# Attention with an FFN on one core: row rounding moved to GpSimd, the diagonal mask moved from TensorE into VectorE's maxima, 28 places for probabilities, and a new order of steps

### What is the reference?

```
xn  = layernorm(x)                            # x: 2048 tokens x 256, bf16
q, k, v = xn@Wq+bq, xn@Wk+bk, xn@Wv+bv        # 16 query heads, 4 key heads, 16 wide; rope on q and k
att = softmax(where(causal, q@k.T / 4, min))  # 2048 x 2048 for each of 16 heads, in f32, then bf16
ctx = (att @ v) @ Wo
moe = sum over the top 2 of 8 experts of share * ((silu(xn@w_gate) * (xn@w_up)) @ w_down)   # inner 176, f32
sh  = ((silu(xn@sw_gate) * (xn@sw_up)) @ sw_down) * sigmoid(xn@shared_gate_w)               # inner 704, f32
out = x + ctx + moe + sh
```

### Which lines change?

- The step `high` (rounding a tile's hidden rows) goes from ScalarE to GpSimd; `split_low` (the remainders of the shared weights, at the start) goes from VectorE to GpSimd; GpSimd's zeroing of the second half of `k_z` becomes eight steps placed among its others.
- The 256 matrix products that add the mask in the first pass are gone. For the 256 units on the diagonal VectorE's reduction becomes one instruction that adds a mask of 512 columns, writes the sum back to the bank and keeps its maximum.
- From block 6 on there are 28 places for probabilities in place of 12 (the rest lie over `x_t` and `x_in`, free by then), and `values` takes four key tiles at once in place of two. The epilogue's buffers move to half of `k_z`, `cmat` has three places in place of four.
- The order strings of all five engines are replaced.

```diff
@@ -38,8 +38,11 @@
 M_BANKS, E_BANKS, GU_BANKS = 2, 2, 2
 P_RING = 12
 AT_ONCE = 2
+
+DEEP_FROM, DEEP_RING, DEEP_AT_ONCE = 6, 28, 4
 WIDE_FROM = 13
 QTE_RING = 4
+C_RING = 3
 STAGE = 4
 F_RING = 3
 PIECES_GU, PIECES_DN = 4, 2
...
@@ -117,9 +120,26 @@
     return sum(key_tiles(n) for n in range(b)) + j + 1
 
 
+def at_once(b):
+    return DEEP_AT_ONCE if b >= DEEP_FROM else AT_ONCE
+
+
 def pair(b, j):
 
-    return range(j, j + AT_ONCE)
+    return range(j, j + at_once(b))
+
+
+DEEP_TILE = sum(key_tiles(b) for b in range(DEEP_FROM))
+
+
+def p_place(tile):
+
+    return tile % (P_RING // GROUP) if tile < DEEP_TILE else (tile - DEEP_TILE) % (DEEP_RING // GROUP)
+
+
+def p_last(tile):
+
+    return max((m for m in range(tile) if p_place(m) == p_place(tile)), default=None)
 
 
 def in_gate_bank(step, n):
...
@@ -137,64 +157,64 @@
         "o": "turn_out", "g": "gate", "u": "up", "d": "down", "r": "rest", "k": "rank", "t": "turn_x",
         "l": "lift", "w": "project"},
     "dve": {"a": "stats", "n": "norm", "x": "store_xt", "v": "vstore", "l": "logit", "b": "gates", "r": "rope",
-        "k": "route", "h": "split_low", "s": "silu", "y": "mix", "z": "resid", "f": "final_dve"},
+        "k": "route", "s": "silu", "y": "mix", "z": "resid", "f": "final_dve"},
     "act": {"a": "root", "b": "sub", "c": "evac", "x": "xround", "t": "tanh_b", "k": "softmax", "h": "split",
-        "i": "take_e", "e": "exp", "o": "out", "j": "take_x", "g": "tanh", "u": "copy_u", "s": "high",
-        "d": "chunk_out", "l": "lifted", "w": "at"},
+        "i": "take_e", "e": "exp", "o": "out", "j": "take_x", "g": "tanh", "u": "copy_u", "d": "chunk_out",
+        "l": "lifted", "w": "at"},
...
+            if j % at_once(b) == 0:
                 values.append(("values", b, j))
     tiles = [(c, t) for c in range(CHUNKS) for t in range(tiles_of(c))]
...
+        "split_low": ("pool", [("split_low", n) for n in range(PIECES_GU + PIECES_DN)]),
         "raw_e": ("sp", [("raw_e", e) for e in range(E)]), "take_e": ("act", [("take_e", e) for e in range(E)]),
...
+        "high": ("pool", [("high", *s) for s in tiles]), "low": ("pool", [("low", *s) for s in tiles]),
         "down": ("pe", [("down", *s) for s in tiles]),
...
@@ -433,19 +454,28 @@
 
 
         y_places = [flat.rearrange("p (r c) -> p r c", c=TOP * HID) for flat in (
-            x_t[:, 1, :].bitcast(F32),
             *(w[:, :, :].rearrange("p k n -> p (k n)").bitcast(F32)[:, 0:KT * WS_COLS // 512 * 512] for w in ws_gu),
             *(w[:, :, :].rearrange("p t n -> p (t n)").bitcast(F32) for w in ws_dn))]
         y_got = [flat[:, n, :] for flat in y_places for n in range(flat.shape[1])]
         assert len(y_got) >= NT
-        spare = x_in[:, :, :].rearrange("p n c -> p (n c)")
+        spare = k_z[:, 0, :, :].rearrange("p h t -> p (h t)")
         x_ep = spare[:, 0:2 * TPB * HID].rearrange("p (r n c) -> p r n c", r=2, n=TPB)
         at_b = spare[:, 2 * TPB * HID:4 * TPB * HID].rearrange("p (r n c) -> p r n c", r=2, n=TPB)
-        o_t = x_t[:, 0, :].rearrange("p (r k t) -> p r k t", r=2, k=KT)
+        o_t = spare[:, 4 * TPB * HID:4 * TPB * HID + 2 * KT * BLK].rearrange("p (r k t) -> p r k t", r=2, k=KT)
 
         flat_o_bank = ps_o[:, :].bitcast(BF16)
         bank_gu = [ps_gu[:, n, :, :].rearrange("p a b -> p (a b)") for n in range(GU_BANKS)]
         flat_d = ps_d[:, :, :].rearrange("p a b -> p (a b)")
+
+        p_places = [flat.rearrange("p (r c) -> p r c", c=BLK) for flat in (
+            prob[:, :, :].rearrange("p r c -> p (r c)"), x_t[:, :, :].rearrange("p k t -> p (k t)"),
+            x_in[:, :, :].rearrange("p n c -> p (n c)")[:, 0:2 * GROUP * BLK])]
+        p_tiles = [flat[:, n:n + GROUP, :] for flat in p_places for n in range(0, flat.shape[1], GROUP)]
+        assert len(p_tiles) == DEEP_RING // GROUP
+
+        def p_tile(b, j):
+
+            return p_tiles[p_place(keys_through(b, j) - 1)]
 
...
                     cols = slice(n * E_ALL // E_PARTS, (n + 1) * E_ALL // E_PARTS)
                     nc.gpsimd.tensor_tensor(we[e % 2][:, 1, cols], raw_e[:, cols], we[e % 2][:, 0, cols].bitcast(F32),
                                             ALU.subtract).then_inc(s_low_e, 1)
+                if step[0] == "split_low":
+                    n = step[1]
+                    after(pool, s_split, ("split", n))
+                    nc.gpsimd.tensor_tensor(part(1, n), landing[n], part(0, n).bitcast(F32),
+                                            ALU.subtract).then_inc(s_split_low, 1)
+                if step[0] == "zero":
+                    n = step[1]
+                    if n == 0:
+
+                        after(pool, s_stats, ("stats", NB - 1))
+                    cols = slice(n * T // ZERO_PIECES, (n + 1) * T // ZERO_PIECES)
+                    nc.gpsimd.memset(k_z[:, 1, :, cols].bitcast(F32), 0.0).then_inc(s_zero, 1)
                 if step[0] == "negate":
                     b = step[1]
                     after(pool, s_fold, ("fold", b))
-                    if b >= QTE_RING:
-                        pool.wait_ge(m_free, m_no[("join", b - QTE_RING)] + 1)
+                    if b >= C_RING:
+                        pool.wait_ge(m_free, m_no[("join", b - C_RING)] + 1)
                     if b == 0:
                         pool.wait_ge(s_zero, 2)
-                    rows = cmat[:, b % QTE_RING, :, :].rearrange("p t (h r) -> p t h r", h=GROUP)
+                    rows = cmat[:, b % C_RING, :, :].rearrange("p t (h r) -> p t h r", h=GROUP)
                     nc.gpsimd.tensor_copy(rows[:, :, :, NEG_ROW], negc[:, b % 2, :, :]).then_inc(c_high, 1)
                     pool.wait_ge(c_high, b + 1)
...
                     after(pool, e_exp, ("exp", b, j, GROUP - 1))
-                    slot = nth[("exp", b, j, 0)] % P_RING
-                    square = prob[:, slot:slot + GROUP, off:off + P]
+                    square = p_tile(b, j)[:, :, off:off + P]
                     nc.gpsimd.affine_select(out=square, in_=square, pattern=[[0, GROUP], [1, P]],
                                             compare_op=ALU.is_ge, fill=0.0, base=0,
...
                                             ALU.mult).then_inc(h_ok, 1)
+                if step[0] == "high":
+                    n = nth[step]
+                    after(pool, h_ok, ("hidden", *step[1:]))
+                    if n >= F_RING:
+                        pool.wait_ge(dn_done, n - F_RING + 1)
+                    rows = slice(0, rows_of(*step[1:]))
+                    nc.gpsimd.tensor_copy(h_hi[rows, n % F_RING, :], h_sb[rows, n % 2, :]).then_inc(hi_ok, 1)
                 if step[0] == "low":
                     n = nth[step]
...
                     after(act, e_full, ("escore", b, j, h))
-                    if n >= P_RING:
-                        act.wait_ge(pv_done, (n - P_RING) // GROUP + 1)
-                    nc.scalar.activation(prob[:, n % P_RING, off:], e_bank(step)[:, off:],
+                    if h == 0 and p_last(n // GROUP) is not None:
+                        act.wait_ge(pv_done, p_last(n // GROUP) + 1)
+                    if h == 0 and n // GROUP == DEEP_TILE:
+
+                        act.wait_ge(s_scatter, 16 * TOP * NT)
+                        after(act, s_proj, ("proj", NB - 1, 2 * KINDS + 1))
+                    nc.scalar.activation(p_tile(b, j)[:, h, off:], e_bank(step)[:, off:],
                                          ACT.Exp, scale=SCALE).then_inc(e_exp, 1)
                 if step[0] == "out":
...
                     nc.scalar.copy(u_sb[rows, n % 2, :], up).then_inc(u_ok, 1)
-                if step[0] == "high":
-                    n = nth[step]
-                    after(act, h_ok, ("hidden", *step[1:]))
-                    if n >= F_RING:
-                        act.wait_ge(dn_done, n - F_RING + 1)
-                    rows = slice(0, rows_of(*step[1:]))
...
                                                 ALU.subtract).then_inc(s_wr, 1)
-                if step[0] == "split_low":
-                    n = step[1]
-                    after(dve, s_split, ("split", n))
-                    nc.vector.tensor_tensor(part(1, n), landing[n], part(0, n).bitcast(F32),
-                                            ALU.subtract).then_inc(s_split_low, 1)
                 if step[0] == "store_xt":
                     b = step[1]
...
                     dve.wait_ge(m_full, slot + 1)
-                    nc.vector.tensor_reduce(mx[:, i % TPB, h, kb:kb + 1], ps_m[:, slot % M_BANKS, 0:width(i, kb)],
-                                            AX.X, ALU.max).then_inc(m_free, 1)
+                    made, largest = ps_m[:, slot % M_BANKS, 0:width(i, kb)], mx[:, i % TPB, h, kb:kb + 1]
+                    if kb == BLOCKS[b][1]:
+
+                        if slot == m_no[("max", 0, 0, 0, 0)]:
+                            dve.wait_ge(s_const, 48)
+                        nc.vector.tensor_tensor_reduce(made, made, mask_m[:, BLK - width(i, kb):BLK], 1.0, NEG, ALU.add,
```

(93 more changed lines are left out.)

45 lines of the change are left out of this document (4 added, 41 removed), and 1 row of the table LETTERS.

### What does the profiler show before the change?

How to read it: one execution, slowest core, us unless ns; L and a number is a source line. 1 busy time by engine, 2 the same in 40 slices (tenths; PEclk the granted TensorE clock), 3 DMA queues, 4 the chain that set the end, 5 groups by cost and what they waited for, 6 DMA issues and landing times.

```text
span 565.2 us, 11932 instructions
## 1 busy us (share of the span) xinstructions
PE 519.9 (92%) x3738; PEld 317.2 (56%) x3738; DVE 482.7 (85%) x1012; ACT 466.6 (83%) x1082; POOL 306.5 (54%) x419
## 2 busy tenths in 40 slices
PE   0889999999999999999999999999999999989870
PEld 0447888755465555556665666565555555654340
DVE  8988989988999989998889999888898866655794
ACT  3885654888788889897988889998999999989981
POOL 6023477567868578724355666174355734745343
PEclk9989999999999999999999999999999999999996
DMA  8411406404540452563245552438337345432544
GB/s 258 130 42 35 120 2 212 145 2 155 172 146 20 154 168 73 145 214 104 95 151 196 186 188 82 172 121 195 114 122 239 110 156 178 154 137 82 189 142 130
DMA packets 36287, 76.80 MB, mean 136 GB/s; under 512 B 11392, under 2 KB 25728, under 8 KB 32080
## 3 DMA queue, kind: packets, MB, share of 16 engines
q1 hardware_dynamic: 32992, 67.89, 37.2%
q0 software_dynamic: 3232, 8.15, 4.2%
HBM read 53.45 MB, written 25.07 MB: 139 GB/s over the span
## 4 chain that ended last, share of the span: by engine, by line
PE 66%; DVE 13%; ACT 8%; DMA 6%; issue 5%; SPq 0%; POOL 0%; POOLq 0%; ACTq 0%; DVEq 0%
PE ps_m L1253 18%; PE ps_e L1275 16%; PE ps_gu L1330 11%; PE ps_d L1350 8%; DMA we<-scr_w 6%; PE ps_o L1293 5%; ACT prob L845 5%; DVE mx L1083 3%; DVE y_all L1140 3%; PE ps_m L1256 2%; PE ps_gu L1205 2%; PE ps_m L1302 1%; ACT y_all L812 1%; DVE stats L948 1%; PE ps_gu L1217 1%
## 5 line engine op out<-in xcount | busy, mean ns | idle before, releaser
L1083 DVE TENSOR_REDUCE mx<-ps_m 128x1 f32<-128x512 f32 (+3 forms) x640 | 362.9, 605 | 53.6 <-PE ps_m L1256 26.5
L845 ACT ACTIVATE prob<-ps_e 128x512 bf16<-128x512 f32 (+3 forms) x592 | 298.9, 545 | 38.8 <-PE ps_e L1275 33.9
L1253 PE MATMUL ps_m<-k_z,q_st 128*128 128x512 bf16 (+3 forms) x640 | 220.2, 353 | 1.2 <-DVE mx L1083 1.0
L1275 PE MATMUL ps_e<-qte,k_z 128*128 128x512 bf16 (+3 forms) x592 | 196.7, 352 | 2.5 <-ACT prob L845 0.8
L754 POOL TENSOR_TENSOR work<-u_sb,work 128x256 f32<-128x256 f32 x94 | 68.6, 731 | 91.1 <-DVE work L1128 88.9
L1253 PEld LDWEIGHTS ps_m<-k_z,q_st 128*128 128x128 bf16 x640 | 61.4, 96 | 69.6 <-DVE mx L1083 45.6
L1275 PEld LDWEIGHTS ps_e<-qte,k_z 128*128 128x128 bf16 x592 | 56.2, 97 | 63.4 <-ACT prob L845 43.1
L767 POOL TENSOR_TENSOR h_lo<-work,h_hi 128x256 fp32r<-128x256 f32 x63 | 46.4, 738 | 40.1 <-ACT h_hi L881 39.9
L1330 PE MATMUL ps_gu<-x_r,ws_gu 128*128 128x256 f32 x352 | 67.2, 315 | 0.1
L1330 PE MATMUL ps_gu<-x_c,we 128*128 128x256 f32 x276 | 55.9, 317 | 4.1 <-DMA we<-scr_w 3.9
L744 POOL TENSOR_SCALAR_AFFINE_SELECT prob<-prob 128x512 bf16<-128x512 bf16 x64 | 41.1, 645 | 34.1 <-ACT prob L845 33.1
(11 more groups left out here) (139 smaller groups left out, 616.5 us busy)
## 6 DMA issues: line engine op xcount, KB each, us to landing
we<-scr_w SPq DMA_DIRECT2D x23, 1280.0 KB, 5.9
scr_w<-we SPq DMA_DIRECT2D x8, 1280.0 KB, 8.0
land<-in_wex SPq DMA_DIRECT2D x8, 640.0 KB, 5.0
scr_s<-in_blank SPq DMA_DIRECT2D x1, 2967.0 KB, 16.1
land<-scr_s SPq DMA_DIRECT2D x23, 128.0 KB, 3.4
ws_gu<-scr_y SPq DMA_DIRECT2D x10, 256.0 KB, 4.7
x_in<-in_x SPq DMA_DIRECT2D x8, 256.0 KB, 3.9
out<-y_all SPq DMA_DIRECT2D x8, 256.0 KB, 2.2
```

What stands on the lines that cost most here:

```text
L845: nc.scalar.activation(prob[:, n % P_RING, off:], e_bank(step)[:, off:], ACT.Exp, scale=SCALE).then_inc(e_exp, 1)
L1083: nc.vector.tensor_reduce(mx[:, i % TPB, h, kb:kb + 1], ps_m[:, slot % M_BANKS, 0:width(i, kb)], AX.X, ALU.max).then_inc(m_free, 1)
L1253: mm = pe.matmul(bank, q_st[:, g % HALF, i * P:(i + 1) * P], k_z[:, g % HALF, h, kb * BLK:kb * BLK + w], start=True, stop=kb < qb)
L1275: mm = pe.matmul(e_bank(step)[:, off:], k_z[:, BLOCKS[b][0] % HALF, h, j * P:(j + 1) * P], qte[:, b % QTE_RING, off:], start=True, stop=True)
```

### How long did it take before?

| | before |
|---|---|
| median of three runs | 565.93 us |
| profiled execution | 566.9 us, span 565.2 us |
| TensorE matmul, busy | 519.9 us (92%), 3738 instructions |
| VectorE, busy | 482.7 us (85%), 1012 instructions |
| ScalarE, busy | 466.6 us (83%), 1082 instructions |
| GpSimd, busy | 306.5 us (54%), 419 instructions |
| chain that ended last | PE 66%, DVE 13%, ACT 8%, DMA 6%, issue 5% |
| granted TensorE clock, mean of the span | 0.987 |

### What did the forecast say?

The prediction took TensorE, VectorE and ScalarE to bound the kernel together, with ScalarE's exponentials setting the end. Its sum was 566 - 22 (last 115 us) + 5 (FFN tiles on GpSimd), about 549 us, range 530 to 568 us.

### What happened to the run time?

The kernel now needs 1.5% less time.

The change made the kernel faster by about half of what was forecast: 557.66 us median (556.45 to 558.75, 4 runs) against 565.73 us of the kernel before in the same call, a ratio of 0.9847 with a 95% interval of 0.9811 to 0.9882.

The account below looks back on a forecast made before the run.

Parts of the forecast that it names:

- TensorE, VectorE and ScalarE bound the kernel together: From 200 to 300 us TensorE always busy, VectorE 89 and ScalarE 88 of 100 us; from 450 to 520 us ScalarE over 90%.
- ScalarE's relief would shorten the last 115 us by 20 to 25 us: With 38.0 us of rounding off ScalarE, exponentials fall less far behind in the last 115 us; 22 us in the sum.
- that middle as nothing to 10 us: In the middle VectorE, 89% busy, can gain only its idle tenth; counted as gaining nothing up to 10 us.
- 5 us for the longer way of an FFN tile on GpSimd: Each FFN tile takes a longer way on GpSimd, which gets 94 roundings; 5 us added back to the time.
- the 75% that was allowed: GpSimd, given 94 roundings of up to 69 us in all, stays below 75% of the span.
- 0 to 15 us more on VectorE for the masked maximum: Masked maximum costs about the plain reduction (411 against 420 ns), up to 60 ns more for writing the bank; 0 to 15 us.
- VectorE keeps its count of instructions: On VectorE, the change leaves the number of instructions as it was.
- The feared 150 ns each: Strongest way to slower: 256 masked maxima cost 150 ns more each, 38 us on VectorE, about 580 us; chance of slower 0.14.
- 15 to 28 us of issue time off TensorE: Dropping 256 mask products, 55.2 us recorded with overlap, frees 15 to 28 us on TensorE, half being the upper bound.
- Deeper places and fours of values remove hand-overs: Deeper places and fours of values remove hand-overs, helping the last 115 us shrink by about 20 to 25 us; no separate size.

### Why was the prediction right in direction, and where its sum failed?

The forecast was a faster kernel at 549 us with 530 to 568 us as the range; it came out faster, at 557.66 us. The gain was 8.1 us where 17 were forecast.

**The main cause.** The gain comes from the new order of steps, with the 28 places that it uses, together with the rounding off ScalarE, and from neither alone. Old order means the order strings of the kernel before. With the rounding moved to GpSimd and the old order kept, the kernel took 569.3 us against 565.6 us before; with the masked maximum added to that, 570.3 us; with all the code of the change and the old order, 578.0 us; with the whole change but the rounding back on ScalarE, 575.7 us. Together they give 557.7 us, and still 561.6 us with the mask back on TensorE. The rounding was put into the old order, and back into the new one, at one place each, so these two prices hold for those places. In the trace the gain shows on VectorE: it waited 47.2 us for the score products of the first pass before and 25.5 us after, and between 40 and 48 us in every run with the old order, whatever part of the change it had; in the new order 42.6 us with the rounding back on ScalarE, 34.6 us with the mask back on TensorE, and 26.0 us with the rounding on no engine. VectorE's idle time fell by 22.6 us and its busy time grew by 13.2 us, which is the 9.4 us by which the span is shorter. Which change in the strings took these waits away was not tried. Every engine works through its list strictly in turn, so an engine that is freed of work does not run ahead; it waits at the next step whose input the other lists have not made yet. The page PSUM — Partial Sum Buffer of the Trainium skill, in its section on engine and sequencer instructions, calls the queues of ScalarE, VectorE and GpSimd strict FIFO; the traces agree, in that ScalarE's wait grew by 19.5 us when 22.7 us of its busy time went.

**TensorE, VectorE and ScalarE bound the kernel together.** This holds as far as it was tried. Freeing ScalarE alone gave nothing: with the rounding left out on every engine and the old order, the kernel took 565.3 us, ratio 0.9985 (0.9956 to 1.0013). Freeing TensorE of the 256 mask products alone gave nothing either (565.8 us, 1.0005), though VectorE took them over there. Freeing VectorE alone was not tried.

**ScalarE's relief would shorten the last 115 us by 20 to 25 us.** This is the step that failed; the sum put it at 22 us. It took the relief as worth time by itself, since ScalarE was over 90% busy there. The old kernel began its 488th exponential at 449.7 us and had 115.5 us to go; the new one began the same exponential at 442.4 us and had 113.4 us to go. So the last stretch became 2.1 us shorter, and 7.3 us were gained before it, almost all between 300 and 450 us: at the 270th exponential the lead was 0.8 us. The forecast had counted that middle as nothing to 10 us and put nothing of it into the sum. At the end ScalarE was still full (20.0 of 20 us from 500 to 520 us). The sum read the busy share of the last stretch, and not what the freed time would turn into under fixed lists: in the old order, a wait. That the total still came within the range is luck in part, since the time was gained in another stretch than the one forecast, and with the help of the new lists, to which the sum gave no term.

**5 us for the longer way of an FFN tile on GpSimd.** Right in size for the old order, 0.9% between the rounding nowhere and on GpSimd (0.9985 to 1.0073), which is 5 us; there GpSimd makes 10% of the chain, with tiles, weight remainders and row scatters in one queue from 128 to 158 us. A part of these 5 us may be TensorE's clock, granted at 0.83 from 20 to 40 us with the rounding on GpSimd and at 0.91 with it nowhere; that was not separated. For the kernel that was forecast it was too high: in the new order no price is seen, with ratios of 0.9847 with the rounding on GpSimd and 0.9836 with it nowhere, 0.1% apart with overlapping intervals. GpSimd's share of 64% stayed below the 75% that was allowed.

**0 to 15 us more on VectorE for the masked maximum.** Right in size: 8.0 us with that part alone, 31 ns each. That VectorE keeps its count of instructions was wrong: each masked maximum is two, and 256 reads of the accumulator with 141 ns each came on top. The feared 150 ns each would be what the two records add up to; they overlap, and masked maxima of 512 columns in a row begin 0.65 us apart, where plain ones take 0.64 us.

**15 to 28 us of issue time off TensorE.** This was too much by the one measure at hand: with the masked maximum alone TensorE's recorded busy time fell by 7.7 us, from 519.9 to 512.2 us. The sum took no term for it, and rightly so for the old order, where the kernel then took 565.8 us against 565.6 us (1.0005). In the new order the mask's move is worth about 3 us (0.9847 with it, 0.9898 with the mask back on TensorE), with overlapping intervals.

**Deeper places and fours of values remove hand-overs.** Not in the old order, where they brought nothing: 578.0 us with all the code of the change. Whether the new order needs them stays open. Four key tiles for four heads are 16 probabilities in one `values` step, so its strings cannot run on 12 places; an order as good that keeps to 12 was not tried. Nor was the new order tried with both the mask and the rounding in their old places.

### What carries over to other kernels?

In this kernel, whose three full engines work through fixed, interleaved lists and are 83 to 92% busy, taking 38 us off one of them was worth nothing until the lists were laid out again. Price such a change by the waits that its new order removes on the busy engines, not by the work moved. Before reordering, the question can be asked cheaply by leaving the work out on every engine: here that gave 0.9985 in the old order, so the relief alone could not pay there. And to see where time was gained, compare when the same step begins in both traces: a stretch that begins at a fixed time and ends with the kernel holds the whole gain, wherever it was made. A receiver with a low mean share can still be full where it matters: GpSimd was 54% busy over the span before, but 50.3 of 70 us from 130 to 200 us, and in the old order its queue became the chain there once the roundings joined it (54.5 of 70 us).

### What did the runs show that was not expected?

The new order is fragile: with one rounding of 0.4 us per tile on the other engine, put there without laying out the lists again, it is 18 us slower, more than the whole change gained.

The remainders of the shared weights take GpSimd about twice VectorE's time (1.68 us for 704 columns, against 0.88 us before), and one of them was seen to run beside a slow VectorE step: while it ran on GpSimd, a rope addition of 64 partitions by 512 took 1.96 us, where the same form had a mean of 417 ns before. From the timeline of after (start us, us, instruction):

```profile
31.25 2.37 POOL L741 TENSOR_TENSOR ws_dn<-qte,ws_dn 128x768 fp32r<-128x768 f32 x1
31.93 1.96 DVE L1054 TENSOR_TENSOR o_all<-y_all 64x512 bf16<-64x512 bf16 x1
```

The VectorE addition ends 0.27 us after the GpSimd one. The multiplication just before it began 0.03 us ahead of the GpSimd instruction and took its usual 0.68 us, while that instruction took 2.37 us, where the other of its shape took 1.81 us. All rope additions together took 9.7 us after and 5.1 us before. The page SBUF — State Buffer of the Trainium skill, in the section on who interferes with whom, says that a VectorE operation on two tensors in SBUF contends with GpSimd's reads; these two records agree. No run here took this contention away, so its share in the time is not known.
